# Later down-projection loads, earlier splitting, and two more groups projected down in three fp32r passes

### What does this kernel compute?

```python
# layer 0: 16 experts of 176 units, and a shared one of 704 units
g = jnp.einsum('nh,ehi->eni', h, w_gate)
u = jnp.einsum('nh,ehi->eni', h, w_up)
y = jnp.einsum('eni,eih->enh', jax.nn.silu(g) * u, w_down)
routed = jnp.einsum('enh,ne->nh', y, comb)
...
# layer 1: 32 experts of 96 units, top 8
g = jax.nn.silu(jnp.einsum('th,ehi->eti', xt, w_gate))
u = jnp.einsum('th,ehi->eti', xt, w_up)
y = jnp.einsum('eti,eih->eth', g * u, w_down)
out = jnp.einsum('eth,te->th', y, full_w)
```

### Which lines change?

Down weights are loaded two groups behind the gate and up weights. The high and low parts have tables of how far they go at each group, up to a group further than before. Groups 7 and 8 join `SPLIT_DOWN`. The parts of group 7's down weights are made between the layers.

```diff
-AHEAD_SILU = 4
-LEAD = 4
-BETWEEN = 3
+DOWN_BEHIND = 2
...
-SPLIT_DOWN = (5, 6, 9, 10, 11, 12)
+SPLIT_DOWN = (5, 6, 7, 8, 9, 10, 11, 12)
 DOWN_HIGH_AT = {2: (5,), 3: (6,), 7: (9,), 8: (10,), 9: (11,), 10: (12,)}
-DOWN_LOW_AT = {3: (5, 6), 7: (9,), 8: (10,), 9: (11,), 10: (12,)}
-PREPARED_AT, BETWEEN_SPLIT = 2, (2.5, 2.75)
+DOWN_LOW_BEFORE = {4: (6,), 7: (8,), 8: (9,), 10: (11,)}
+DOWN_LOW_AT = {3: (5,), 9: (10,), 10: (12,)}
+HIGH_TO = {0: (4.5, 5), 1: (5.5, 6), 2: (7.25, 7.5), 3: (8.25, 8.5), 4: (9.25, 9.75), 5: (10.25, 10.25), 6: (10.75, 10.75),
+           7: (12.5, 13)}
+LOW_TO = {0: (4.5, 5), 1: (5.5, 6), 2: (7.25, 7.5), 3: (8.25, 8.75), 4: (9.25, 9.75), 5: (10.5, 10.5),
+          7: (11.25, 12.25), 8: (12.25, 13)}
+HIGH_FIRST, BETWEEN_LOW, BETWEEN_HIGH = {0: 4, 7: 12}, 10.75, 11.5
+DOWN_BETWEEN, DOWN_FIRST = 7, {7: (8,)}
+PREPARED_AT = 2
...
+            for j in range(GROUPS):
+                load_gate_up(j)
+                if j < DOWN_RING:
+                    load_down(j)
+                elif j >= DOWN_RING + DOWN_BEHIND:
+                    load_down(j - DOWN_BEHIND)
...
+            for j in range(GROUPS - DOWN_BEHIND, GROUPS):
+                load_down(j)
...
@@ ScalarE, experts @@
-                high.until(first + AHEAD_SILU)
+                high.until(HIGH_FIRST[first])
+                for n in DOWN_FIRST.get(first, ()):
+                    down_high(n)
                 for j in range(first, last + 1):
                     units_out(j)
+                    before, behind = HIGH_TO.get(j, (0, 0))
+                    high.until(before)
                     if j + 2 <= last:
-                        high.until(j + LEAD + 0.5)
                         silu(j + 2)
-                        high.until(j + LEAD + 1)
+                    high.until(behind)
                     for n in DOWN_HIGH_AT.get(j, ()):
                         down_high(n)
@@ ScalarE, between the layers @@
-            high.until(G0 + BETWEEN_SPLIT[0])
...
             root(2)
-            high.until(G0 + BETWEEN_SPLIT[1])
+            down_high(DOWN_BETWEEN, (0,))
...
-            high.until(G0 + BETWEEN)
+            down_high(DOWN_BETWEEN, (1,))
             features(B["hT_built"], R[1])
+            high.until(BETWEEN_HIGH)
             root(3)
@@ VectorE, experts @@
-                    low.until(j + LEAD + 0.5)
+                    before, behind = LOW_TO.get(j, (0, 0))
+                    low.until(before)
+                    if j == first and j in SPLIT_DOWN:
+                        unit_low(j)
+                    for n in DOWN_LOW_BEFORE.get(j, ()):
+                        down_low(n)
                     gated(j + 2)
                     if j + 1 in SPLIT_DOWN:
                         unit_low(j + 1)
-                    low.until(j + LEAD + 1)
+                    low.until(behind)
                     for n in DOWN_LOW_AT.get(j, ()):
                         down_low(n)
...
-                low.until(last + 1 + BETWEEN_SPLIT[0])
+                low.until(LOW_TO.get(last - 1, (0, 0))[1])
@@ VectorE, between the layers @@
             moments(2, x)
+            low.until(BETWEEN_LOW)
             dve.wait_ge(B["scores"], 1)
...
-            low.until(G0 + BETWEEN_SPLIT[1])
+            down_low(DOWN_BETWEEN)
 
             features(B["hT_built"], R[1])
```

More of the change, by code:

```diff
@@ L376, in _, with load_gate_up @@
             sp.dma_start(late[:, :], a["late"]).then_inc(LD["late"], 16)
-            for j in range(GROUPS):
+            def load_gate_up(j):
                 for b in range(SPLIT_BLOCKS):
@@ L381, in _, with load_down @@
                     sp.dma_start(raw[:, j % RING, b, :], a["weights"][j, :, b, :]).then_inc(ld_w[j % RING][b], 16)
+            def load_down(j):
                 if j >= DOWN_RING:
@@ L548, in units_out, with down_high @@
                 act.activation((unitT_hi if j in SPLIT_DOWN else unitT)[:, j % 2, :], ps[6 + j % 2][:, :], ACT.Copy).then_inc(F["copied"], 1)
-            def down_high(j):
+            def down_high(j, pieces=range(DOWN_PIECES)):
                 n = nth_split(j)
@@ L554, in down_high @@
                     act.wait_ge(F["down"], SPLIT_DOWN[n - DOWN_SLOTS] + 1)
-                for p in range(DOWN_PIECES):
+                for p in pieces:
                     act.activation(down_piece("hi", j, p), down_piece("raw", j, p), ACT.Copy).then_inc(F["down_hi"], 1)
```

### Where does the old version spend its time?

One profiled execution on the slowest core, in us unless ns is written; L12 is line 12 of the kernel. 1 busy time (PEld: TensorE's weight loads), 2 busy tenths in 40 slices (PEclk: granted clock), 3 DMA queues, 4 the chain that ended last, 5 costly groups with the idle time before them and its releaser, 6 DMA issues.

```text
span 103.8 us, 1829 instructions; the slowest of 8 cores (103.2 to 103.8 us)
## 1 busy us (share of the span) xinstructions
PE 97.5 (94%) x554; PEld 75.0 (72%) x556; DVE 84.3 (81%) x220; ACT 73.2 (71%) x147; POOL 46.9 (45%) x59
## 2 busy tenths in 40 slices
PE   6979999999979999999999999879999999999990
PEld 2336766665758877678888889837888878897990
DVE  6559989777984689999499998857769999995951
ACT  5559597979851499988597973974199999664410
POOL 7751989999229203974040405004000999700000
PEclk9999999999999999999999999999999999999999
DMA  2989998899999996029699999999992000000001
GB/s 31 190 190 314 319 317 260 302 346 268 253 310 303 328 344 267 24 49 330 245 273 316 284 324 333 325 297 327 335 330 82 0 0 6 0 0 3 0 0 51
DMA packets 6779, 21.47 MB, mean 207 GB/s; under 512 B 881, under 2 KB 1778, under 8 KB 6770
## 3 DMA queue, kind: packets, MB, share of 16 engines
q1 hardware_dynamic: 6626, 21.23, 65.4%
q10 hardware_dynamic: 144, 0.13, 0.4%
HBM read 21.23 MB, written 0.13 MB: 206 GB/s over the span
## 4 chain that ended last, share of the span: by engine, by line
PE 87%; DVE 4%; DMA 3%; ACT 1%; issue 1%; SPq 0%; DVEq 0%; ACTq 0%
PE ps L1039 35%; PE ps L1062 12%; PE ps L1079 8%; PE ps L1051 5%; PE ps L898 5%; PE ps L930 4%; PE ps L885 4%; DMA mem<-in_mem 3%; PE ps L949 1%; PE ps L942 1%; PE ps L912 1%; PE ps L1104 1%; PE ps L866 1%; DVE k_bd L672 1%; PE ps L909 1%
## 5 line engine op out<-in xcount | busy, mean ns | idle before, releaser
L349 POOL TENSOR_TENSOR w_lo<-raw,w_hi 128x512 fp32r<-128x512 f32 x19 | 33.4, 1779 | 37.7 <-ACT w_hi L445 37.7
L445 ACT ACTIVATE w_hi<-raw 128x512 fp32r<-128x512 f32 x48 | 27.6, 628 | 0.0
L349 DVE TENSOR_TENSOR w_lo<-raw,w_hi 128x512 fp32r<-128x512 f32 x33 | 24.9, 794 | 0.1
L1039 PE MATMUL ps<-w_hi,hT_hi 128*128 128x512 f32 (+2 forms) x52 | 22.2, 426 | 0.0
L1039 PE MATMUL ps<-w_lo,hT_hi 128*128 128x512 f32 (+2 forms) x52 | 20.5, 393 | 0.0
L748 DVE SCALAR_TENSOR_TENSOR arena<-arena,rout,ps 128x96 f32<-128x96 f32 (+10 forms) x59 | 15.2, 325 | 2.9 <-ACT arena L542 2.7
L1039 PE MATMUL ps<-w_hi,hT_lo 128*128 128x512 f32 (+2 forms) x52 | 16.2, 393 | 0.0
L1062 PE MATMUL ps<-w_down,unitT 128*128 128x256 f32 (+1 forms) x56 | 13.4, 381 | 0.0
L542 ACT ACTIVATE arena<-ps,rstd 128x512 f32<-128x512 f32 (+1 forms) x13 | 8.7, 685 | 6.3 <-PE ps L1039 6.2
L626 DVE TENSOR_REDUCE neg_max<-ps 128x2 fp32r<-128x512 f32 x16 | 10.6, 689 | 2.2 <-PE ps L885 2.2
L1039 PEld LDWEIGHTS ps<-w_hi,hT_hi 128*128 128x128 f32 x52 | 9.8, 188 | 2.8 <-issue 0.6
(11 more groups left out here) (166 smaller groups left out, 148.9 us busy)
## 6 DMA issues: line engine op xcount, KB each, us to landing
raw<-in_weights SPq DMA_DIRECT2D x26, 512.0 KB, 9.2
w_down<-in_weights SPq DMA_DIRECT2D x13, 512.0 KB, 9.3
late<-in_late SPq DMA_DIRECT2D x1, 224.0 KB, 5.6
proj<-in_proj ACTq DMA_DIRECT2D x1, 131.0 KB, 3.1
x<-in_x SPq DMA_DIRECT2D x1, 128.0 KB, 3.0
mem<-in_mem SPq DMA_DIRECT2D x1, 128.0 KB, 3.2
out_x<-x SPq DMA_DIRECT2D x1, 128.0 KB, 1.7
gather<-in_gather SPq DMA_DIRECT2D x1, 72.0 KB, 11.5
```

The lines of the kernel that those rows point to most:

```text
L349: eng.tensor_tensor(piece("lo", j, p), piece("raw", j, p), piece("hi", j, p).bitcast(F32), ALU.subtract).then_inc(lo_done[who], 1)
L445: high = Splitter(act, "A", lambda o, i: act.activation(o, i, ACT.Copy))
L1039: m = pe.matmul(o, rows_part[:, k, :], weights_part[:, slot, b, k * UNITS:k * UNITS + n], start=(i == 0), stop=(i == len(steps) - 1))
```

### What were the times without the change?

| | before |
|---|---|
| time, median | 105.67 us (105.64 to 105.7) |
| time of the profiled execution | 105.63 us |
| its span, slowest core (all cores) | 103.8 us (103.2 to 103.8) |
| TensorE, busy in the span | 97.5 us (94%) |
| VectorE | 84.3 us (81%) |
| ScalarE | 73.2 us (71%) |
| GpSimd | 46.9 us (45%) |
| granted TensorE clock | full in all 40 slices |
| TensorE share of the chain that ended last | 87% |

### Did it help?

New time over old: 1.0168, so slower.

The changed kernel takes 108.18 us (median; 106.76 to 116.87) against 105.97 us for the kernel before beside it. The ratio is 1.0168, 95% interval 1.0119 to 1.0218: slower by 1.8 us, 1.3 to 2.3. The prediction was 105.2 us, at most 105.75.

What follows compares the result with a forecast made beforehand. The prediction took TensorE to bound the kernel where the change acts. From 105.67 us it subtracted 0.62 for the down projections of groups 7 and 8 and added 0.2 lost at the end: about 105.2 us, range 104.85 to 105.75.

Steps and rivals of the forecast that it cites:

- TensorE bounds the kernel, loads bound nothing, the new load order brings no time itself: From 38 us to the end: TensorE works back to back but for about 2 us, never waiting for weights; order gains nothing.
- The down projection of groups 7 and 8 gives 0.31 us each: Down projections of groups 7 and 8: 1.42 us each in three fp32r passes against 1.73 plain, 0.62 us saved together.
- The earlier splitting only frees slots of ScalarE and VectorE: Gate and up work moved ahead of layer 1: brings no time itself, only frees slots of ScalarE and VectorE.
- three pieces off VectorE's list in layer 1: About three gate and up pieces moved ahead of layer 1, set against four added VectorE items of 0.6 to 0.7 us.
- Between the layers the additional piece delays the cast by 0.1 to 0.2 us, which TensorE's first passes cover: Between the layers: one 0.69 us VectorE piece becomes two against 0.51 us idle; cast 0.1 to 0.2 us late, covered.
- ScalarE's three additional pieces: Ahead of the square root: three extra ScalarE pieces fit about into its idle 1.96 us.
- 0.1 to 0.3 us are lost ahead of the last transpose: At the end: group 11's low down part precedes the last gating, while the transpose would come 0.6 us sooner; 0.1-0.3 us lost.
- The strongest way to a slower kernel: VectorE, full from 80 to 90 us, falls behind; low parts of groups 11, 12 and last gating cost 1 us: 106.0 us.

### Why was the prediction wrong?

Main cause. The end of layer 0 came 1.35 us later, since VectorE had no room for the gate and up work that was moved there. Measured on each core from the start of group 6's gate pass to the transposes behind the residual, that stretch took 8.96 us before and 10.3 us after. With the load order and the earlier splitting but without the fp32r split of groups 7 and 8 it also took 10.3 us. With the three additional 128x512 pieces of VectorE cut to 8 columns it took 9.5 us, and with GpSimd's pieces of groups 6 to 12 cut in that way 8.96 us. So the delay needs both the moved pieces and the collisions with GpSimd's pieces, beside which a 128x64 subtraction took 1.26 instead of 0.23 us, two 128x512 pieces 2.36 instead of 1.28 us, and five 4.37 instead of 3.28 us.

Point by point:

- "TensorE bounds the kernel, loads bound nothing, the new load order brings no time itself": right. With the load order alone the ratio to the kernel before was 1.0007 (0.9969 to 1.0046).
- "The down projection of groups 7 and 8 gives 0.31 us each": right in the chain, 1.42 and 1.43 us where the plain one took 1.73.
- "The earlier splitting only frees slots of ScalarE and VectorE": this is the step that failed. The prediction took three pieces off VectorE's list in layer 1 as a credit and never entered them as a debit in layer 0. TensorE's lack of waits there was read as room. VectorE had 2.3 us free from 46 to 67 us. The three pieces took 1.8 us of it (3 times 0.6). Collisions with GpSimd cost 3.2 us where they had cost 1.2, so 2.0 us came on top: 1.0 us on the small subtraction, 1.1 us on one pair of pieces and 1.1 us on a row of five, less the 1.2 us of before. That is 1.5 us too much, and 1.35 us were measured. The last gating of layer 0 shows the same lateness: it came 4.63 us after the group's first pass instead of 4.05. Its place behind a down weight's low parts is not the reason, since in the same order but with GpSimd's pieces cut short it came at 3.82 us.
- "Between the layers the additional piece delays the cast by 0.1 to 0.2 us, which TensorE's first passes cover": right that it costs nothing, and the delay was smaller. Counted from the start of the transposes, the cast began at 4.37 us instead of 4.33, and the first gate passes of layer 1 at 4.74 instead of 4.73. ScalarE's three additional pieces fitted into its idle time, as expected: its work for the next norm began 6.16 us after the transposes instead of 6.13.
- "0.1 to 0.3 us are lost ahead of the last transpose": the mechanism was right and the size was too small. From the transposes to the end, the kernel is 0.25 us shorter, not 0.62, so 0.37 us were lost: the last gating began at 97.32 us behind four down pieces, with no pause on VectorE.
- The strongest way to a slower kernel was looked for in layer 1, where VectorE was full, at a cost of 1 us. The time was lost at the end of layer 0, where VectorE's rows had not been summed. That layer 1 has no room either is shown by the split of groups 7 and 8 with the former lead: layer 0 took 8.96 us, and the rest 3.0 us more than in the changed kernel (108.36 us in all).
- The clock was not foreseen. Layer 0's late end adds two waits of TensorE, 0.44 and 0.43 us, just ahead of one of 0.73 us that was there. In four of nine runs of the changed kernel one core then had a mean granted clock of 0.98 and a span near 106 us. In a run where that was profiled, with the same late end, the granted clock was at its lower level, 1.2 GHz, for the passes after the waits, and that core lost 1.47 us. With two more idle multiplications in the wait for the residual no core's mean clock was under 0.997, and the ratio was 1.0051 instead of 1.0168. By the Trainium skill, TensorE: Matmul & The Clock Gate, Part 1, the level of the clock follows how busy the array has been recently. The runs here agree: a mean clock near 0.98 was seen in 6 of 12 compared runs with the added waits, and in none of 65 without them.

The sum as measured: 1.35 us later, 0.25 us sooner, makes 1.1 us of schedule. The measured 1.8 us (1.3 to 2.3) leaves about 0.7 us. The falls of the clock can fill a part of it (1.47 us on one core where one was profiled, and such a core in four of nine runs). In two more of the nine a core was as long (106.2 and 106.3 us) at a mean clock of 0.997, so how much of the 0.7 us is the clock's is not shown. In the kernel with the additional idle multiplications the slowest core took 104.8 us (median) against 103.8 us in the kernel before beside it, 1.0 us as the sum wants, but the whole time was only 0.5 us longer (0.1 to 0.9). That difference stays open.

### What carries over to other kernels?

Moving work earlier is a debit where it lands: sum the helper engine's busy time over that stretch and compare it with its idle time, even where the main engine never waits. Count an allowance for collisions where VectorE and GpSimd both run subtractions with two inputs in the on-chip buffer: here each of three cost VectorE 1.0 to 1.1 us, and the moved work fitted without them (ratio 0.9949) and not with them (1.0168). And where a short dependent chain follows, a delay of an engine's work can cost a second time through the clock, so put fillers into a new wait before judging a schedule.

### What did the runs show of the hardware that was not expected?

- A GpSimd 128x512 subtraction takes 1.29 us when VectorE leaves room. Against an unbroken row of VectorE's two-input subtractions one took 5.12 us. When GpSimd had begun first, a VectorE subtraction of 128x64 took 1.26 instead of 0.23 us.
- Less than a microsecond more waiting can go with a fall of the clock: with 0.44 and 0.43 us of additional waits one core had a mean clock of 0.98 in four of nine runs, and with about 0.43 us of idle multiplications put into the second wait none did in six.
